# Conditioned two-layer block on 8 cores: the last quarter of the adapter weight by feature halves, FiLM tables in two operations, and a new order of work

## The chip, the cores and the metric

The kernel runs on the 8 cores of one Trainium2 chip. Each core takes 16 of the 128 sequences; no core waits for another. The time is the device time of the slowest core, in microseconds (us); a run's figure lies a little above the span of its slowest core in the profile.

## What is computed

Two layers share the conditioning vector `cond` (128 x 256). `x` is 128 x 64 x 256, all float32. Cut to what matters:

```python
# layer 0: a rank-8 adapter whose four factors come from the conditioner
h = gelu(layernorm(cond) @ W1 + b1)
a1, bb1, a2, bb2 = split(h @ W2 + b2, 4)      # each (B, 256, 8)
y = einsum('btd,bdr->btr', x, a1); y = einsum('btr,bdr->btd', y, bb1)
y = gelu(y)
y = einsum('btd,bdr->btr', y, a2); y = einsum('btr,bdr->btd', y, bb2)
x = y + x
# layer 1: attention and MLP, each behind rmsnorm and FiLM
scale, shift = split(cond @ film_w + film_b, 2)
h = rmsnorm(x, norm_w) * (1 + scale) + shift
x = x + softmax(h Wq (h Wk)^T / 16) (h Wv) Wproj      # with biases
x = x + gelu(film(rmsnorm(x)) @ mlp_w1 + b1) @ mlp_w2 + b2
```

`W2` of the conditioner (256 x 8192, 8 MB) is the largest input; `bb2` is its last quarter, and every step of layer 1 starts from the sum `y + x`.

## The kernel before

Features lie on the partitions, in `KT` = 2 halves of 128. The 1024 tokens of a core are `NCH` = 4 chunks of 256. Each engine has its own instruction list, written out by hand as a row of calls, and semaphores tie the lists together; an engine runs its list strictly in order.

**Transfers.** SyncE (SP) issues all of them on one queue: `cond`, the conditioner's weight as 16 pieces of 512 KB (`w2c_sb(m)[:, k, odd]`, for quarter `m`, half `k` of the inner dimension, and parity `odd` of the rank), `x` behind the first quarter, then the first FiLM weight (`film_raw0`), the query and key weights (`qk_sb`), the value and projection weights (`vp_in_sb`), the first MLP weight, the second FiLM weight, the second MLP weight.

**Layer 0.** `factor_open(m)` starts the sum of quarter `m` with its bias, and `factor(m, k, odd)` adds one piece with four matmuls, one for each 32-row group. ScalarE (ACT) copies the sum out (`factor_evacuate`). Quarters 0 and 2 are transposed (`a_transpose`) and contracted with the tokens (`to_rank`); quarters 1 and 3 are brought into chunk order by one matmul (`order_b`), copied out by ACT (`ordered_evacuate`), and multiplied back to features by eight matmuls (`from_rank`), which write the four banks `ps_c`. VectorE (DVE) adds `x` to each bank (`mixed(c)`, four operations of 128x512), which gives `x1[c]`. `keep_busy(n)` issues n matmuls of 128x128 whose result nobody reads.

**Layer 1.** `film_products(f)`, a copy by DVE (`film_evacuate`), `film_transpose(f)` and `make_film(f)` (four small DVE operations) give the scale and shift tables `film[f]`. `score_weights`, `value_weights` and `bias_products` fuse weights. For each chunk: `square` (ACT), `mean_square` (TensorE, PE), `inv_rms` (ACT), `gain` (GpSimd, POOL: x1 times scale), `norm_film` (DVE: times the inverse rms, then plus shift), `keys`, `values`, `score_products`, `row_max`, `exp_scores`, `normalize`, `probs_transpose`, `attend`, `attended` (which gives the input of the MLP half), and then the same norm once more with index n = 1, split into a high and a low part (`high_h2`, `low_h2`). The MLP is 16 steps `up(n)` and 16 steps `down(n)`, eight of each for a pair of chunks; `up(0)` waits for `low_h2(1)`. The MLP weights are split into high and low parts by ACT (`high`) and DVE (`low`) in the gaps of the attention part.

## Time and profile before

| | us |
|---|---|
| median of 3 runs | 125.28 (125.05 to 126.35) |
| the profiled execution's own time | 124.07 |
| its span, slowest core (core 7) | 122.3 |
| spans of all cores | 120.0 to 122.3 |
| PE busy on core 7 | 108.5 of 122.3 |

Times in the profile count from the first instruction of a core. The profiled execution took 1.21 us less than the median of the runs; 1.77 us of its own time lie around the span.

### The profile page before, as it was taken

The numbers are of one execution on the slowest core, as the hardware profiler recorded it, in microseconds if no ns is written. First come the engines' busy times: TensorE is split into PE (matmuls) and PEld (weight loads), VectorE is DVE, ScalarE is ACT, GpSimd is POOL, SyncE is SP. The second block draws the span as 40 slices with busy tenths as digits, with TensorE's granted clock in tenths as the row PEclk, the third lists the DMA queues.
The fourth block names the chain that finished last, engine by engine and source line by source line (L and its number), as shares of the span: only waits on it lengthen the run. The fifth ranks groups of instructions, "written<-read, shape, count | busy, mean of one in ns | idle before, by whom it ended". The sixth has DMA issues, their size and how long they took to land.

```text
span 122.3 us, 1896 instructions; the slowest of 8 cores (120.0 to 122.3 us)
## 1 busy us (share of the span) xinstructions
PE 108.5 (89%) x708; PEld 79.2 (65%) x708; DVE 59.5 (49%) x132; ACT 58.4 (48%) x124; POOL 13.2 (11%) x26
## 2 busy tenths in 40 slices
PE   0159969996999999999997999999999999999990
PEld 0057423341546768877786888788888888888860
DVE  1170011000111999758389999293486648262521
ACT  4502010037302789965658769694999044412000
POOL 7000000000003393000016003040000000000000
PEclk9999999999679999889999999999999999999999
DMA  2899999999999980000000000000000040000004
GB/s 84 225 280 322 301 339 331 330 339 352 350 324 350 339 301 21 5 5 0 0 0 0 5 0 0 0 0 0 0 0 0 5 172 0 0 0 0 3 0 172
DMA packets 4088, 15.15 MB, mean 124 GB/s; under 512 B 472, under 2 KB 488, under 8 KB 3696
## 3 DMA queue, kind: packets, MB, share of 16 engines
q1 hardware_dynamic: 4080, 15.04, 37.4%
q8 instruction: 5, 0.08, 0.2%
q14 instruction: 3, 0.02, 0.1%
HBM read 13.99 MB, written 1.05 MB: 123 GB/s over the span
## 4 chain that ended last, share of the span: by engine, by line
PE 70%; DMA 16%; SPq 8%; DVE 3%; issue 1%
DMA stream<-cond_w 16%; SPq L349 6%; PE ps_q L990 6%; PE ps_c L974 6%; PE ps_q L818 6%; PE ps_q L820 6%; PE ps_q L819 6%; PE ps_c L818 6%; PE ps_c L819 6%; PE ps_c L820 6%; PE ps_q L852 3%; PE ps_c L1015 2%; PE ps_c L962 2%; PE ps_q L1054 2%; PE ps_q L891 2%; PE ps_c L1000 2%
## 5 line engine op out<-in xcount | busy, mean ns | idle before, releaser
L510 ACT ACTIVATE x_sb<-ps_q,head_sb 128x512 f32<-128x512 f32 x16 | 11.0, 689 | 11.4 <-PE ps_q L820 11.4
L725 DVE TENSOR_TENSOR gelu_lo<-x_sb,gelu_hi 128x512 fp32r<-128x512 f32 x16 | 11.6, 724 | 7.1 <-ACT x_sb L510 6.1
L397 POOL TENSOR_TENSOR stream<-stream,film_sb 128x512 f32<-128x512 f32 x8 | 10.0, 1265 | 34.5 <-DVE stream L715 30.6
L891 PE MATMUL ps_q<-stream,hid 128*32 128x256 f32 x128 | 12.8, 528 | 1.0 <-DMA stream<-cond_w 1.0
L818 PE MATMUL ps_q<-h_hi,w_hi 128*128 128x512 f32 x32 | 13.0, 405 | 0.0
L820 PE MATMUL ps_q<-h_lo,w_hi 128*128 128x512 f32 x32 | 12.5, 391 | 0.0
L819 PE MATMUL ps_q<-h_hi,w_lo 128*128 128x512 f32 x32 | 12.5, 390 | 0.0
L820 PE MATMUL ps_c<-gelu_lo,w_hi 128*128 128x512 f32 x32 | 12.4, 389 | 0.0
L818 PE MATMUL ps_c<-gelu_hi,w_hi 128*128 128x512 f32 x32 | 12.4, 389 | 0.0
L819 PE MATMUL ps_c<-gelu_hi,w_lo 128*128 128x512 f32 x32 | 12.4, 389 | 0.0
L891 PEld LDWEIGHTS ps_q<-stream,hid 128*32 128x32 f32 x128 | 4.3, 143 | 7.3 <-issue 4.5
L630 DVE COPY a_sb<-ps_c 128x256 f32<-128x256 f32 x2 | 0.8, 424 | 16.2 <-PE ps_c L904 16.2
L990 PE MATMUL ps_q<-vp_sb,stream 128*128 128x257 f32 x32 | 8.2, 399 | 0.0
L974 PE MATMUL ps_c<-stream,g_sb 128*128 128x256 f32 x32 | 8.2, 400 | 0.0
L674 DVE TENSOR_TENSOR stream<-stream,film_sb 128x512 f32<-128x512 f32 x8 | 7.0, 873 | 0.3
L436 ACT ACTIVATE b_rows<-ps_q 128x256 f32<-128x256 f32 x2 | 0.8, 383 | 13.1 <-PE ps_q L891 13.1
L974 PEld LDWEIGHTS ps_c<-stream,g_sb 128*128 128x128 f32 x32 | 6.2, 197 | 1.1 <-issue 0.2
L820 PEld LDWEIGHTS ps_q<-h_lo,w_hi 128*128 128x128 f32 x32 | 6.0, 188 | 1.3
L722 DVE CAST gelu_hi<-x_sb 128x512 fp32r<-128x512 f32 x8 | 3.4, 428 | 7.1 <-PE ps_c L820 5.1
L820 PEld LDWEIGHTS ps_c<-gelu_lo,w_hi 128*128 128x128 f32 x32 | 6.0, 188 | 1.3
L818 PEld LDWEIGHTS ps_c<-gelu_hi,w_hi 128*128 128x128 f32 x32 | 6.0, 188 | 1.3
L819 PEld LDWEIGHTS ps_c<-gelu_hi,w_lo 128*128 128x128 f32 x32 | 6.0, 188 | 1.2
(128 smaller groups left out, 182.6 us busy)
## 6 DMA issues: line engine op xcount, KB each, us to landing
stream<-cond_w SPq DMA_DIRECT2D x16, 512.0 KB, 16.0
stream<-mlp_w SPq DMA_DIRECT2D x2, 1024.0 KB, 21.0
x_sb<-x_t SPq DMA_DIRECT2D x1, 1024.0 KB, 12.5
film_raw<-film SPq DMA_DIRECT2D x2, 512.0 KB, 19.1
out_t<-gz SPq DMA_DIRECT2D x4, 256.0 KB, 2.1
qk_sb<-qk_t SPq DMA_DIRECT2D x1, 512.0 KB, 19.0
vp_in_sb<-v_t_proj SPq DMA_DIRECT2D x1, 512.0 KB, 19.1
head_sb<-cond_head SPq DMA_DIRECT2D x1, 306.0 KB, 5.3
```

Of the source, the lines that this page charges most:

```text
L349: sp.dma_start(w2c_sb(m)[:, k, odd], w2c_d[m, k, odd]).then_inc(w2c_in[m][k][odd], 16)
L397: pool.tensor_tensor(per_seq(to), per_seq(x1[c]), of_film(f, 0, c), ALU.mult).then_inc(gain_done[f], 1)
L510: act.activation(gelu_f[:, n % UR, :], u_slot[n % UR][:, :], ACT.Gelu, bias=cols["mlp_b1"][:, j:j + 1]).then_inc(gelu_done, 1)
L674: dve.tensor_tensor(per_seq(h), per_seq(h), of_film(n, 1, c), ALU.add).then_inc(h_done[n], 1)
L725: dve.tensor_tensor(gelu_lo[:, n % UR, :], gelu_f[:, n % UR, :], f32(gelu_hi[:, n % UR, :]), ALU.subtract).then_inc(gelu_lo_done, 1)
L818: pe.matmul(outp, w_hi, r_hi, start=start, stop=False)
L819: pe.matmul(outp, w_lo, r_hi, start=False, stop=False)
L820: return pe.matmul(outp, w_hi, r_lo, start=False, stop=stop)
L852: last = pe.matmul(half(ps, d), lhs[:, j, d * P:(d + 1) * P], rhs[:, j, :], start=(j == 0), stop=(j == KT - 1))
L891: last = pe.matmul(factor_ps[m][32 * g:32 * g + 32, :], hid[:, k, odd, :], w2c_sb(m)[:, k, odd, g, :], start=False, stop=ends)
L974: last = pe.matmul(half(ps_c[c], e), g_sb[:, k, e * P:(e + 1) * P], h1[c][:, k, :], start=(k == 0), stop=(k == KT - 1))
L990: last = pe.matmul(v_ps[c][j], h1[c][:, k, j * P:(j + 1) * P], vp_sb[:, k, :], start=(k == 0), stop=(k == KT - 1))
```

## The change

The last quarter of the conditioner's weight is laid out by halves of the output features. Its first half comes as two transfers of 512 KB (`pairs_in` 0 and 1), its second as one of 512 KB and two of 256 KB (`ends_in`). `last_factor(h, k)` computes half `h` of the factor with eight matmuls of 128 columns per inner half, into two different banks; each half is copied, ordered (`order_half`), copied again (`ordered_half`) and multiplied back (`from_rank_half`) by itself, and `mixed(c, h)` adds `x` to one half of a chunk, 128x256 at a time. `order_half(1)` waits until all four sums of half 0 are taken (`x1_half`). `make_film` is two operations on 128x64 in place of four on 128x16, with tables of addends and factors that DVE and POOL fill at the start. The number of `keep_busy` matmuls falls from 8 to 4 (2, 1, 1 in the last quarter in place of 2, 2, 2, and none in place of 2 ahead of `up(0)`). The lists of PE, ACT and DVE stand in a new order from there to the last `down`.

The core of the diff:

```diff
@@ -343,15 +366,20 @@
         @block.sync
         def _(sp):
             sp.dma_start(cond_sb[:, :], cond_d).then_inc(cond_in, 16)
-            for m in range(4):
+            for m in range(3):
                 for k in range(KT):
                     for odd in range(2):
-                        sp.dma_start(w2c_sb(m)[:, k, odd], w2c_d[m, k, odd]).then_inc(w2c_in[m][k][odd], 16)
+                        sp.dma_start(w2c_sb(m)[:, k, odd].rearrange("p g d -> p (g d)"),
+                                     w2c_d[m, k, odd]).then_inc(w2c_in[m][k][odd], 16)
                         if (m, k, odd) == (0, 0, 0):
                             sp.dma_start(head_sb[:, :], rows_d).then_inc(head_in, 16)
                             sp.dma_start(b2_sb[:, :, :], b2_d).then_inc(b2_in, 16)
                 if m == 0:
                     sp.dma_start(x_t[:, :, :, :], x_d).then_inc(x_in, 16)
+            for n in range(3):
+                sp.dma_start(last_rows(n // KT, n % KT), w2c_pairs_d[n]).then_inc(pairs_in[n], 16)
+            for odd in range(2):
+                sp.dma_start(last_rows(KT - 1, KT - 1, odd), w2c_ends_d[odd]).then_inc(ends_in[odd], 16)
...
             def factor_evacuate(m):
                 act.wait_ge(factor_mm, m + 1)
-                to = (a_rows[0], b_rows, a_rows[1], b_rows)[m]
+                to = (a_rows[0], b_rows, a_rows[1])[m]
                 act.activation(to[:, :], factor_ps[m], ACT.Copy).then_inc(factor_out, 1)

-            def ordered_evacuate(n):
-                act.wait_ge(b_ordered, n + 1)
-                act.activation(b_sb[n][:, :], ordered_ps, ACT.Copy).then_inc(b_done, 1)
+            def factor_half(h):
+                act.wait_ge(factor_mm, 4 + h)
+                act.activation(b_rows[:, h * P:(h + 1) * P], last_ps[h], ACT.Copy).then_inc(factor_out, 1)
+
+            def ordered_evacuate():
+                act.wait_ge(b_ordered, 1)
+                act.activation(b_sb[0][:, :], ordered_ps, ACT.Copy).then_inc(b_done, 1)
+
+            def ordered_half(h):
+                act.wait_ge(b_ordered, 2 + h)
+                act.activation(b_sb[1][:, h * P:(h + 1) * P], half_ordered_ps[h], ACT.Copy).then_inc(b_done, 1)
...
             def make_film(f):
-                weight = cols["norm1_w" if f == 0 else "norm2_w"]
+
                 dve.wait_ge(derived, 4 * KT + 2)
                 dve.wait_ge(film_turned[f], 1)
-                for k in range(KT):
-                    dve.tensor_scalar(film[f][:, 0, k, :], film_ps[f][:, 0, k, 0:B], film_b1[f][:, k:k + 1],
-                                      weight[:, k:k + 1], ALU.add, ALU.mult).then_inc(film_done[f], 1)
-                    dve.tensor_scalar(film[f][:, 1, k, :], film_ps[f][:, 1, k, 0:B],
-                                      film_b[f][:, KT + k:KT + k + 1], None, ALU.add).then_inc(film_done[f], 1)
-
-            def mixed(c):
-
-                dve.wait_ge(z_mm[1], 1)
+                dve.tensor_tensor(film[f][:, :, :, :], film_ps[f][:, :, :, 0:B], per_batch(film_add[f]),
+                                  ALU.add).then_inc(film_step[f], 1)
+                dve.wait_ge(film_step[f], 1)
+                dve.wait_ge(derived, 4 * KT + 6)
+                dve.tensor_tensor(film[f][:, :, :, :], film[f][:, :, :, :], per_batch(film_mul[f]),
+                                  ALU.mult).then_inc(film_done[f], 1)
+
+            def mixed(c, h):
+
+                dve.wait_ge(z_mm[1], h + 1)
                 dve.wait_ge(x_in, 16)
-                dve.tensor_tensor(flat(x1[c]), ps_c[c][:, :], flat(x_t[:, c]), ALU.add).then_inc(x1_done, 1)
+                dve.tensor_tensor(x1[c][:, h, :], half(ps_c[c], h), x_t[:, c, h, :],
+                                  ALU.add).then_inc((x1_half, x1_done)[h], 1)
...
+            for c in range(NCH):
+                mixed(c, 0)
             film_evacuate(0)
-            mixed(0)
-            mixed(1)
+            mixed(0, 1)
             make_film(0)
+            mixed(1, 1)
+            mixed(2, 1)
             square_sum(0, 1)
-            mixed(2)
-            mixed(3)
+            mixed(3, 1)
             bias_evacuate()
             norm_film(0, 0)
+            square_sum(0, 2)
             bias_vectors()
-            square_sum(0, 2)
...
+            def last_factor(h, k):
+
+                for odd in range(2):
+                    if odd == 0 and (h, k) != (1, KT - 1):
+                        pe.wait_ge(pairs_in[h * KT + k], 16)
+                    if (h, k) == (1, KT - 1):
+                        pe.wait_ge(ends_in[odd], 16)
+                    ends = k == KT - 1 and odd == 1
+                    for g in range(R // 2):
+                        last = pe.matmul(last_ps[h][32 * g:32 * g + 32, :], hid[:, k, odd, :],
+                                         w2c_last[:, h, k, odd, g, :], start=False, stop=ends)
                 if ends:
...
+            def order_half(h):
+
+                pe.wait_ge(factor_out, 4 + h)
+                if h == 0:
+                    pe.wait_ge(gz_done, NCH)
+                else:
+                    pe.wait_ge(x1_half, NCH)
+                pe.matmul(half_ordered_ps[h], chunk_order[:, :], b_rows[:, h * P:(h + 1) * P], start=True,
+                          stop=True).then_inc(b_ordered, 1)
+
+            def from_rank_half(h):
+
+                pe.wait_ge(b_done, 2 + h)
+                if h == 0:
+                    pe.wait_ge(y_done, 2)
+                for c in range(NCH):
+                    last = pe.matmul(half(ps_c[c], h), b_sb[1][rows_of(c), h * P:(h + 1) * P], y_sb[1][rows_of(c), :],
+                                     start=True, stop=True)
+                last.then_inc(z_mm[1], 1)
...
-            factor(3, 0, 0)
             a_transpose(1)
             pe.wait_ge(const_done, 1)
             keep_busy(2)
-            factor(3, 0, 1)
+            last_factor(0, 0)
             to_rank(1)
-            factor(3, 1, 0)
-            keep_busy(2)
-            factor(3, 1, 1)
-            keep_busy(2)
-            order_b(1)
+            last_factor(0, 1)
+            order_half(0)
+            keep_busy(1)
+            last_factor(1, 0)
+            from_rank_half(0)
+            last_factor(1, 1)
+            keep_busy(1)
+            order_half(1)
             film_products(0)
-            from_rank(1)
+            from_rank_half(1)
             film_transpose(0)
             score_weights()
...
+            score_products(2)
             score_products(3)
-            pe.wait_ge(v_out, TT * (NCH - 1))
-            keep_busy(2)
```

The lists of ACT and of the MLP steps move in the same way: on ACT `square(0, 3)` goes ahead of `high(0, 0)`, `t_evacuate(0)` ahead of `high(1, 0)`, and the exponentials of chunks 2 and 3 behind `high_h2(1)`; on PE `down(0)`, `attend(2)` and `probs_transpose(2)` stand among the first `up` steps.

Three places in the lists, each before and after. The first is PE's list from the transpose of quarter 2 to the ordering matmul of the last quarter. L891 is a piece of a factor, L904 the transpose, L917 `to_rank`, L1054 `keep_busy`, L926 `order_b`, L947 `film_products`; one more piece of the last quarter stands ahead of the transpose. Before:

```order
L904 MATMUL ps_c<-chunk_order,a_rows 128x128 x2
L1054 MATMUL ps_q<-ones_f 128x128 x2
L891 MATMUL ps_q<-stream,hid 32x256 x4
L917 MATMUL ps_c<-gz,a_sb 32x256 x8
L891 MATMUL ps_q<-stream,hid 32x256 x4
L1054 MATMUL ps_q<-ones_f 128x128 x2
L891 MATMUL ps_q<-stream,hid 32x256 x4
L1054 MATMUL ps_q<-ones_f 128x128 x2
L926 MATMUL ps_c<-b_rows,chunk_order 128x256
L947 MATMUL ps_q<-film_raw,head_sb 32x128 x8
```

After, with L956 `last_factor`, L969 the transpose, L982 `to_rank`, L1137 `keep_busy`, L1008 `order_half` and L1017 `from_rank_half`:

```order
L969 MATMUL ps_c<-chunk_order,a_rows 128x128 x2
L1137 MATMUL ps_q<-ones_f 128x128 x2
L956 MATMUL ps_q<-stream,hid 32x128 x8
L982 MATMUL ps_c<-gz,a_sb 32x256 x8
L956 MATMUL ps_q<-stream,hid 32x128 x8
L1008 MATMUL ps_c<-b_rows,chunk_order 128x128
L1137 MATMUL ps_q<-ones_f 128x128
L956 MATMUL ps_q<-stream,hid 32x128 x8
L1017 MATMUL ps_c<-y_sb,b_sb 128x256 x4
L956 MATMUL ps_q<-stream,hid 32x128 x8
L1137 MATMUL ps_q<-ones_f 128x128
L1008 MATMUL ps_c<-b_rows,chunk_order 128x128
```

No piece of the last quarter stands ahead of the transpose any more. One ordering matmul has become two, the first with its multiplying back ahead of the last piece of the weight; the FiLM products and the second multiplying back follow.

The second is DVE's list from the last masking of ranks on. L637 is `own_rows`, L642 `film_evacuate`, L658 `mixed`, L649 and L651 `make_film`, L665 `square_sum`, L626 the copy of the bias rows, L671 the first operation of `norm_film`. Before:

```order
L637 TENSOR_TENSOR y_sb<-ps_c,own_c 128x256
L642 COPY film_rows<-ps_q 128x128
L658 TENSOR_TENSOR stream<-ps_c,x_sb 128x512 x2
L649 TENSOR_SCALAR film_sb<-ps_q,film_b_0,head_sb 128x16
L651 TENSOR_SCALAR film_sb<-ps_q,head_sb 128x16
L649 TENSOR_SCALAR film_sb<-ps_q,film_b_0,head_sb 128x16
L651 TENSOR_SCALAR film_sb<-ps_q,head_sb 128x16
L665 TENSOR_TENSOR row_1<-sq_1 128x256
L658 TENSOR_TENSOR stream<-ps_c,x_sb 128x512 x2
L626 COPY bias_rows<-ps_q 96x256
L671 TENSOR_TENSOR stream<-stream,rstd_0 128x512
```

After, with L679 `own_rows`, L701 `mixed`, L684 `film_evacuate`, L690 and L694 `make_film`, L709 `square_sum`, L668 the bias rows, L715 the first operation of `norm_film`:

```order
L679 TENSOR_TENSOR y_sb<-ps_c,own_c 128x256
L701 TENSOR_TENSOR stream<-ps_c,x_sb 128x256 x4
L684 COPY film_rows<-ps_q 128x128
L701 TENSOR_TENSOR stream<-ps_c,x_sb 128x256
L690 TENSOR_TENSOR film_sb<-ps_q,film_add 128x64
L694 TENSOR_TENSOR film_sb<-film_sb,film_mul 128x64
L701 TENSOR_TENSOR stream<-ps_c,x_sb 128x256 x2
L709 TENSOR_TENSOR row_1<-sq_1 128x256
L701 TENSOR_TENSOR stream<-ps_c,x_sb 128x256
L668 COPY bias_rows<-ps_q 96x256
L715 TENSOR_TENSOR stream<-stream,rstd_0 128x512
```

Four half sums now stand ahead of the copy of the FiLM products, and four more behind it.

The third is PE's list ahead of the MLP. L1008 is `probs_transpose`, L1000 `score_products`, L1015 `attend`, L966 and L962 `mean_square`, L974 `keys`, L990 `values`, L1054 `keep_busy`. Before:

```order
L1000 MATMUL ps_c<-stream 64x64 x8
L1015 MATMUL ps_c<-stream 128x128 x4
L966 MATMUL ps_c<-row_1,ones_f 128x256
L1015 MATMUL ps_c<-stream 128x128 x4
L1008 MATMUL ps_c<-ident,stream 64x64 x4
L962 MATMUL ps_c<-film_raw,ones_f 128x256 x2
L1015 MATMUL ps_c<-stream 128x128 x4
L962 MATMUL ps_c<-film_raw,ones_f 128x256 x2
L974 MATMUL ps_c<-stream,g_sb 128x256 x4
L990 MATMUL ps_q<-vp_sb,stream 128x257 x4
L1000 MATMUL ps_c<-stream 64x64 x8
L1054 MATMUL ps_q<-ones_f 128x128 x2
```

After, with L1091 `probs_transpose`, L1098 `attend`, L1057 `keys`, L1045 and L1049 `mean_square`, L1073 `values`, L1083 `score_products`:

```order
L1073 MATMUL ps_q<-vp_sb,stream 128x257 x4
L1049 MATMUL ps_c<-row_1,ones_f 128x256
L1091 MATMUL ps_c<-ident,stream 64x64 x4
L1098 MATMUL ps_c<-stream 128x128 x8
L1057 MATMUL ps_c<-stream,g_sb 128x256 x4
L1045 MATMUL ps_c<-film_raw,ones_f 128x256 x4
L1057 MATMUL ps_c<-stream,g_sb 128x256 x4
L1073 MATMUL ps_q<-vp_sb,stream 128x257 x4
L1083 MATMUL ps_c<-stream 64x64 x16
```

The keys of chunk 2 have moved behind `attend(1)`, and the transpose and `attend` of chunk 2, with the `keep_busy`, have left this stretch.

## Rows read from the trace of the kernel before

**Rows 1.** The page, the chain that ended last, shares of core 7's span.

```profile
PE 70%; DMA 16%; SPq 8%; DVE 3%; issue 1%
```

**Rows 2.** Spans and mean granted clock of two cores.

```profile
core 2: 120.0 us, clock 0.999
...
core 7: 122.3 us, clock 0.979
```

**Rows 3.** Core 2, chain that ended last: start, us, what.

```profile
33.38 0.64 PE ps_q L891 x8
...
35.87 0.56 PE ps_c L926 x2
36.43 0.57 PE ps_q L947 x16
37.01 1.07 PE ps_c L934 x16
...
38.35 1.73 PE ps_q L852 x8
...
45.06 1.06 PE ps_c L974 x4
```

**Rows 4.** Core 2, timeline of PE (start, us, instruction) in the last quarter.

```profile
28.73 0.64 PE L891 MATMUL ps_q<-stream,hid 128*32 128x256 f32 x8
...
30.54 0.44 PE L904 MATMUL ps_c<-chunk_order,a_rows 128*128 128x128 f32 x2
30.81 0.61 PE L1054 MATMUL ps_q<-ones_f 128*128 128x128 f32 x4
...
32.19 1.05 PE L917 MATMUL ps_c<-gz,a_sb 128*32 128x256 f32 x16
```

**Rows 5.** Core 2, issue and landing of the weight's last piece.

```profile
L349 SPq DMA_DIRECT2D stream<-cond_w x1: 1052/1052/1052, 16.3 to 16.3; - x1
...
DMA to landing us min/median/max: 18.2/18.2/18.2
```

**Rows 6.** Core 2, the same for the query and key weights.

```profile
L356 SPq DMA_DIRECT2D qk_sb<-qk_t x1: 1080/1080/1080, 18.7 to 18.7; - x1
...
DMA to landing us min/median/max: 18.8/18.8/18.8
```

**Rows 7.** Core 2, timeline of DVE, ACT and POOL from the last quarter to the first norms.

```profile
33.31 0.42 DVE L637 TENSOR_TENSOR y_sb<-ps_c,own_c 128x256 f32<-128x256 f32 x1 [1.87 <-PE ps_c L917]
...
36.47 0.38 ACT L440 ACTIVATE b_sb<-ps_c 128x256 f32<-128x256 f32 x1 [0.79 <-PE ps_c L926]
...
38.15 1.29 DVE L658 TENSOR_TENSOR stream<-ps_c,x_sb 128x512 f32<-128x512 f32 x2 [0.78 <-PE ps_c L934]
...
40.28 5.08 POOL L397 TENSOR_TENSOR stream<-stream,film_sb 128x512 f32<-128x512 f32 x4 [3.89 <-DVE film_sb L651]
...
43.05 1.42 DVE L674 TENSOR_TENSOR stream<-stream,film_sb 128x512 f32<-128x512 f32 x1
...
46.28 0.69 DVE L674 TENSOR_TENSOR stream<-stream,film_sb 128x512 f32<-128x512 f32 x1
```

**Rows 8.** Core 2, timeline around the attention of chunk 2 and ahead of the MLP.

```profile
61.49 1.16 DVE L706 TENSOR_TENSOR stream<-stream,row_inv 128x128 f32<-128x128 f32 x1
...
62.71 0.45 PE L1008 MATMUL ps_c<-ident,stream 64*64 64x64 f32 x8 [0.91 <-DVE stream L706]
...
69.98 0.71 PE L1054 MATMUL ps_q<-ones_f 128*128 128x128 f32 x4
```

**Rows 9.** Core 5, timeline of PE at the second FiLM products.

```profile
45.25 0.64 PE L947 MATMUL ps_c<-film_raw,head_sb 128*32 128x128 f32 x16 [0.36 <-DMA film_raw<-film]
```

**Rows 10.** Core 4, timeline of PE, last pieces of the weight and the fused weights.

```profile
30.02 1.07 PE L891 MATMUL ps_q<-stream,hid 128*32 128x256 f32 x16
...
38.26 1.89 PE L852 MATMUL ps_q<-qk_sb 128*128 128x256 f32 x8
```

**Rows 11.** Core 7, one window: busy time of each engine, granted clock, DMA share, GB/s.

```profile
31.00:35.00 4.00, 4.00 (x38) 2.26 (x38) 0.42 (x1) 0.68 (x1) 0.00 (x0) 0.57 1.02 340
```

More of the change, by code:

```diff
@@ L122, in build_program @@
         film_rows = [sb(f"film_rows{f}", [P, P]) for f in range(2)]
-        film_b1 = [sb(f"film_b1_{f}", [P, KT]) for f in range(2)]
+        film_add = [sb(f"film_add{f}", [P, 2, KT]) for f in range(2)]
+        film_mul = [sb(f"film_mul{f}", [P, 2, KT]) for f in range(2)]
         x_t = sb("x_sb", [P, NCH, KT, C])
@@ L253, in build_program @@
         film_turned = [sem(f"film{f}_turned") for f in range(2)]
+        film_step = [sem(f"film{f}_step") for f in range(2)]
         film_done = [sem(f"film_done{f}") for f in range(2)]
@@ L268, in build_program @@
         gz_done = sem("gz_done")
+        x1_half = sem("x1_half_done")
         x1_done = sem("x1_done")
@@ L387, in _ @@
             pool.memset(ones_f[:, :], 1.0).then_inc(memset_done, 1)
+            for f in range(2):
+                pool.memset(film_mul[f][:, 1, :], 1.0).then_inc(memset_done, 1)
             def gain(f, c):
@@ L780, in _ @@
             low_h2(1)
+            query_terms(2)
+            row_max(2)
             query_terms(3)
             row_max(3)
-            low(1, 3)
-            attended(2)
+            normalize(2)
             normalize(3)
-            low(0, 3)
             split_gelu(0)
             split_gelu(1)
+            attended(2)
             attended(3)
             split_gelu(2)
-            split_gelu(3)
             square_sum(1, 2)
             square_sum(1, 3)
+            split_gelu(3)
             split_gelu(4)
-            split_gelu(5)
             norm_film(1, 2)
             norm_film(1, 3)
+            split_gelu(5)
             split_gelu(6)
@@ L835, in factor_open @@
                     pe.wait_ge(factor_out, m - 1)
-                pe.matmul(factor_ps[m], sel[:, :], b2_sb[:, m, :], start=True, stop=False)
+                if m < 3:
+                    pe.matmul(factor_ps[m], sel[:, :], b2_sb[:, m, :], start=True, stop=False)
+                else:
+                    for h in range(KT):
+                        pe.matmul(last_ps[h], sel[:, :], b2_sb[:, m, h * P:(h + 1) * P],
+                                  start=True, stop=False)
             pe.wait_ge(ln_done, KT)
@@ L1099, in _ @@
             mean_square(0, 1)
+            keys(0)
+            values(0)
+            score_products(0)
             film_products(1)
-            keys(0)
             mean_square(0, 2)
-            values(0)
             keys(1)
-            score_products(0)
             values(1)
             score_products(1)
-            keys(2)
-            probs_transpose(0)
-            values(2)
-            film_transpose(1)
-            probs_transpose(1)
-            score_products(2)
-            attend(0)
-            mean_square(0, 3)
-            attend(1)
-            probs_transpose(2)
+            probs_transpose(0)
+            film_transpose(1)
+            values(2)
+            mean_square(0, 3)
+            probs_transpose(1)
+            attend(0)
+            attend(1)
+            keys(2)
             mean_square(1, 0)
-            attend(2)
             mean_square(1, 1)
@@ L1130, in _ @@
             up(3)
+            down(0)
+            attend(2)
             attend(3)
@@ L1148, in _ @@
             up(10)
+            down(8)
+            down(9)
             up(11)
             up(12)
[L1151 to L1155 removed]
             down(10)
```

139 lines of the change are left out of this document (80 added, 59 removed).

## Prediction

> **What bounds the kernel now.** I read the views in this order: the chain that ended last, the spans of the cores, PE's timeline and chain on one quiet core, then the landings of the transfers. The chain lies on PE for 70% of the span and on transfers for 16% [rows 1]: until about 35 us the core waits for the conditioner's weight, and from there to the end PE runs almost without a gap. So what counts ahead of 35 us is how soon PE gets through the last quarter, and behind it only PE's own work, and a wait where PE stands. Core 2 kept its clock, core 7 did not, and they differ by 2.3 us [rows 2]; core 7 ran from 31 to 35 us at 0.57 of the clock [rows 11], so at the lower level of 1.2 GHz for most of it: PE work of 4 x 0.57 = 2.3 us took 4, up to 1.7 us lost. I work the steps out on core 2 and carry them over.
>
> The last piece of the weight lands on core 2 at 16.3 + 18.2 = 34.5 us [rows 5], the query and key weights at 18.7 + 18.8 = 37.5 [rows 6], and `score_weights` runs from 38.35 [rows 3].
>
> **Part 1: the last quarter.** Before, a serial chain starts at PE's last piece but one (33.38 us) and ends with `from_rank` at 37.01 + 1.07 = 38.08 [rows 3]. In the new order the chain is this, from the end of quarter 2 at 28.73 + 0.57 = 29.3 us (0.57 is what such a block takes in a full queue, as L947, which also has 8 matmuls of 128 columns) [rows 3, 4]:
> - ACT's copy, 0.38 and 0.07 to start it [rows 7]: 29.75. PE is idle for it; before, `factor(3, 0, 0)` covered it.
> - transpose and `keep_busy(2)`, 30.54 to 30.81 + 0.61 = 0.88 [rows 4]: 30.6.
> - `last_factor(0, 0)` 0.57, `to_rank` 1.0 [rows 4], `last_factor(0, 1)` 0.57: 32.8. The same matmul columns as before, in twice as many instructions.
> - ACT's copy of half the width (between 0.2 and 0.38, half the row and the row [rows 7]; I take 0.3) and its start, then `order_half(0)` at half of 0.56 [rows 3]: 33.45. PE idles 0.35.
> - `keep_busy(1)` 0.3, `last_factor(1, 0)` 0.57, `from_rank_half(0)` at half of 1.07: 34.9.
> - Now DVE adds four halves. Two full sums take 1.29 [rows 7], so 0.65 each; a half is between 0.33 (half of that) and 0.42 (one operation of 128x256 by itself, L637 [rows 7]), four of them 1.3 to 1.7; I take 1.5: 36.45. PE meanwhile does `last_factor(1, 1)` and a `keep_busy` to 35.8 and then **waits 0.6 us at `order_half(1)`** for `x1_half`. Queued behind it are the FiLM products, `from_rank_half(1)` and all of layer 1.
> - `order_half(1)` 0.3, `film_products` 0.57, `from_rank_half(1)` 0.54, `film_transpose` 0.2: `score_weights` at 38.05, against 38.35.
>
> So on core 2 the part gains 0.3. The last piece of the weight is no longer what is late: DVE's sums end 1.95 us behind its landing. The two transfers of 256 KB may therefore land up to about 1 us later than one of 512 KB would, at no cost. The price of the chain from the end of quarter 2, 8.75 us, is paid in full on a core whose PE comes there late. On core 4 quarter 2 ends near 30.55 and `score_weights` started at 38.26 [rows 10]; there the new chain gives 39.3, a loss of 1.0. On core 7, which lost up to 1.7 to its clock here, it would be a gain of up to 1.7 at full clock. I take **0** for the slowest core, between a loss of 1.0 and a gain of 1.7: the clock may fall again, on this core or another.
>
> **Part 2: to the first keys.** From `score_weights` to `keys(0)` PE needed 45.06 - 38.35 = 6.71 us [rows 3]; `film_products(1)`, 0.57, now stands later, so 6.14. On cores where the second FiLM weight lands late it waited too, 0.36 on core 5 [rows 9], none on cores 2 and 7; behind `score_products(0)` that wait is gone. I take 0.2, between 0 and 0.4. DVE must have the first chunk's norm ready 6.14 us after `score_weights` starts. The table `film[0]` is ready earlier: two operations in place of four. No row has 128x64 from PSUM; between 0.15 and 0.42 each (small ones and 128x256 [rows 7]), 0.5 for both against some 0.8. So POOL's four gains, 5.08 us [rows 7], start some 1.2 us sooner behind the sums and end about 5.1 to 5.4 us behind the start of `score_weights`.
>
> The row to look at is DVE's L674 at 43.05: 1.42 us, beside 0.69 for the same operation without a gain running [rows 7]. The Trainium skill says why (SBUF — State Buffer, "SBUF: two separate sides"): VectorE and GpSimd share a pair of ports, and whichever operation starts first holds it to its end, if the DVE operation reads two SBUF inputs. By that rule the norm of chunk 0 is done at about 6.3 and `keys(0)` waits 0.2; without it the norm is done at 5.5 and nothing waits. The trace agrees with the rule. My sum takes the rows' 1.42 and 0.69 as its two bounds, 0 to 0.7 us of delay, and **0.2 lost**.
>
> **Part 3: attention.** PE's one wait here was 0.91 us ahead of `probs_transpose(2)`: `normalize(2)` took 1.16 us while a gain ran [rows 8]. That transpose now stands behind `up(1)`, `normalize(2)` behind `low_h2(1)`, and no gain runs then: **0.9 gained**. The `keep_busy(2)` ahead of `up(0)`, 0.71 by the row and 0.47 from its start to the next, is gone: **0.55 gained**. What is late next? `probs_transpose(1)` needs `normalize(1)`, which DVE now reaches only behind `low(1, 1)`, `low(1, 2)`, `query_terms(1)`, `row_max(1)`, `make_film(1)` and `low(0, 2)`. Laid out with the rows' durations, it is done 0 to 0.4 us behind the moment when PE is there: **0.2 lost**. And `low_h2(1)`, laid out in the same way behind `attended(1)`, ends about 0.6 us ahead of `up(0)`; that cover is thin, and each tenth beyond it costs a tenth.
>
> **Part 4: the MLP.** The same 96 + 96 matmuls. `down(0)` and both `attend` among the first `up` steps give ACT time for its table load and the gelus; I find no wait, as before none was there. Cost 0. The six new table fills of DVE and two of POOL at the start lie in idle time of both, ahead of the first piece of the weight. Price 0; without that cover some 0.2 us each.
>
> **Sum.** 0 (part 1) + 0.2 - 0.2 (part 2) + 0.9 + 0.55 - 0.2 (part 3) = 1.25, in round numbers **1.2 us gained**. The profiled execution would go from its own 124.07 to 122.9. It was 1.21 below the median of the runs, so for the median 125.28 the forecast is **124.1**. The best ends together: 1.7 + 0.4 + 0.9 + 0.7 = 3.7 gained; the worst: 1.0 + 0.7 + 0.4 lost against 0.9 + 0.47 gained, so 0.7 lost. They won't all meet.
>
> **Rivals.**
> - *The halves do what they are laid out for, 123.4.* If DVE's half sums take 1.3 us or the copies 0.2, and the norms are never late, part 1 gains 0.5 more on the slowest core and the new waits (0.4) are none: 1.2 + 0.7. For it: the slowest core of the profile has up to 1.7 us to win back. Against: the wait for `x1_half` stands in PE's way on every core.
> - *The waits are only moved, 125.2.* `keys(0)`, `probs_transpose(1)` and `up(0)` together wait 1.1 us more than I laid out, since DVE's list is in another order and each of the three hangs on its last few entries. For it: DVE's norms of n = 0 and 1 each stretch from 0.69 to 1.42 when a gain runs [rows 7]. Against: PE's work per chunk gives DVE more room than before.
> - *Slower, 126.8: the serial chain of part 1 at a low clock.* It has three idle places of PE (0.45, 0.35, 0.6) with half the `keep_busy` matmuls between them. If a core comes there late (as core 4) it loses 1.0, and if its clock also falls for the 3.4 us that core 7 shows [rows 11], now in work that nothing covers, 1.7 more: 125.28 - 1.2 + 2.7. It decides the sign as soon as the two cost more than 1.2 us. Against: core 2 kept its clock throughout [rows 2], and core 7's low stretch lay ahead of 35 us.
> - *It does not start early at all*, if the first half's sums are done after the last landing anyway: that is the forecast, whose part 1 is 0.
>
> **Chances.** Forecast (123.5 to 124.8) 0.47, halves 0.19, waits moved 0.20, slower 0.11, others 0.03. A change under 1%, 1.25 us here, can't be told from none by these measurements, so the line lies at 124.03 and 126.53. The forecast's range lies on both sides of the first, 0.21 and 0.26. Faster by over 1%: 0.21 + 0.19 = 0.40. Within: 0.26 + 0.20 + 0.02 = 0.48. Slower: 0.12. The range 123.0 to 126.0 holds the forecast, the moved waits and most of the first rival.
>
> **What the new profile would show.** Right: PE waits 0.4 to 0.9 us at `order_half(1)` with DVE's L701 as what ended it; `score_weights` starts within 1 us of where it did; the wait at `probs_transpose` of chunk 2 is gone, and a small one stands at chunk 1's; no gap behind `up(0)`. Wrong: no wait at `order_half(1)`, or one over 1.2; `up(0)` waiting for `low_h2`; a stretch at 1.2 GHz behind 36 us on the slowest core; the last 256 KB landing more than 1 us later than the last 512 KB did.

## The result and the profile after

| | before | changed |
|---|---|---|
| median of the runs | 125.16 us (124.97 to 126.35, 4 runs) | 123.25 us (122.72 to 123.93, 4 runs) |
| ratio | 1 | 0.986, 95% interval 0.982 to 0.990 |
| profiled execution, own time and span | 124.07, 122.3 | 123.93, 122.1 |

The changed kernel is 1.9 us faster by the medians. Measured again beside the experiments it was 1.4 us faster: 122.87 us, ratio 0.989 (0.983 to 0.994). Medians are over all runs; ratios leave out the executions in which one die of the chip ran slow. As ratios of 125.28 the two are 123.5 and 123.9, for a forecast of 124.1; the first median itself, 123.25, lies just under the 123.5 to 124.8 of the forecast and within the 123.0 to 126.0. The two profiled executions differ by only 0.14 us, since the granted clock of the new one's slowest core (core 3) was 0.50 to 0.64 between 24 and 32 us, ahead of the chain of the last quarter; so I read core 2 stage by stage. Spans and granted clocks of core 2, the slowest core and the fastest, after [rows 2]:

```profile
core 2: 120.6 us, clock 0.972
core 3: 122.1 us, clock 0.972
...
core 6: 118.9 us, clock 1.000
```

**The last quarter.** PE's timeline on core 2, after (start, busy us, line; in brackets the idle time ahead and what ended it), which answers to [rows 3, 4]:

```profile
30.73 0.64 PE L942 MATMUL ps_q<-stream,hid 128*32 128x256 f32 x8
31.88 0.44 PE L969 MATMUL ps_c<-chunk_order,a_rows 128*128 128x128 f32 x2 [0.50 <-ACT a_rows L466]
...
35.03 0.49 PE L1008 MATMUL ps_c<-b_rows,chunk_order 128*128 128x128 f32 x2 [0.40 <-ACT b_rows L470]
...
36.25 0.71 PE L1017 MATMUL ps_c<-y_sb,b_sb 32*128 32x256 f32 x8
...
38.59 0.46 PE L1008 MATMUL ps_c<-b_rows,chunk_order 128*128 128x128 f32 x2 [0.64 <-DVE stream L701]
...
40.20 0.33 PE L1036 MATMUL ps_q<-ident,film_rows 128*128 128x128 f32 x1
40.37 1.89 PE L903 MATMUL ps_q<-qk_sb 128*128 128x256 f32 x8
```

The three idle places of the forecast are there, 0.50, 0.40 and 0.64 for 0.45, 0.35 and 0.6, and what ends the last is `mixed(3, 0)`, DVE's L701, four half sums in 1.42 us. The wait stands on all eight cores. From the end of quarter 2 to `score_weights` it takes 40.37 - 31.37 = 9.0 us; counted as the prediction counts that end (0.57 for the last block) it is 9.1, for 8.75.

**To the first keys and through attention.** The same core; DVE's and POOL's rows answer to [rows 7], PE's to [rows 3, 8]:

```profile
41.31 4.78 POOL L427 TENSOR_TENSOR stream<-stream,film_sb 128x512 f32<-128x512 f32 x4 [2.63 <-DVE film_sb L694]
...
45.23 1.42 DVE L718 TENSOR_TENSOR stream<-stream,film_sb 128x512 f32<-128x512 f32 x1
```

```profile
46.04 0.62 PE L1049 MATMUL ps_c<-row,ones_f 128*128 128x256 f32 x2
46.79 1.97 PE L1057 MATMUL ps_c<-stream,g_sb 128*128 128x256 f32 x8
...
59.12 0.45 PE L1091 MATMUL ps_c<-ident,stream 64*64 64x64 f32 x8
59.50 2.05 PE L1098 MATMUL ps_c<-stream 128*128 128x128 f32 x16
61.39 1.89 PE L1057 MATMUL ps_c<-stream,g_sb 128*128 128x256 f32 x8
63.12 1.89 PE L1045 MATMUL ps_c<-film_raw,ones_f 128*128 128x256 f32 x8
64.85 1.96 PE L1057 MATMUL ps_c<-stream,g_sb 128*128 128x256 f32 x8
66.64 1.90 PE L1073 MATMUL ps_q<-vp_sb,stream 128*128 128x257 f32 x8
68.47 1.15 PE L1083 MATMUL ps_c<-stream 128*64 128x64 f32 x32
69.56 0.50 PE L864 MATMUL ps_q<-h_hi,w_hi 128*128 128x512 f32 x1
```

The norm of chunk 0 ends at 45.23 + 1.42 = 46.65, and `keys(0)` starts at 46.79, 0.13 after the block ahead of it is through: the small wait of the forecast. From there PE has no wait: `probs_transpose(1)` (59.12) comes in time, and nothing stands ahead of `up(0)`. The stretch is 69.56 - 46.79 = 22.77 us, for 25.46 before (70.45 on core 2, less 44.99).

The starts of the stages as means over the eight cores of a profile, in us ("head" is the first `a_transpose` to `score_weights`):

| kernel | head | to `keys(0)` | to `up(0)` | to the end | span |
|---|---|---|---|---|---|
| before | 22.07 | 6.99 | 25.81 | 49.55 | 121.1 |
| changed | 23.12 | 6.43 | 22.77 | 51.10 | 120.6 |
| changed, again | 22.57 | 6.42 | 22.77 | 51.20 | 119.8 |

The 25.81 holds 25.46 on cores 0 to 3 and up to 0.8 more on 4 to 7, whose granted clock was 0.89 to 0.91 between 48 and 56 us; the other profiles with the old order, of experiments 3 and 11, have 25.44 and 25.45. `probs_transpose(2)` and `attend(2)` moved from the third stage to the fourth, 1.27 us where they stood; `film_products(1)` moved from the second to the third, 0.57.

### The profile page after: what moved, and what is told of

Read it like the earlier page. It is cut to its first block, busy times and chain, and to the rows that moved or that the text cites. A ratio compares the mean times of both kernels' runs of the same rounds, so it can differ in the third digit from the quotient of the medians.

```text
span 122.1 us, 1968 instructions; the slowest of 8 cores (118.9 to 122.1 us)
## 1 busy us (share of the span) xinstructions
PE 105.3 (86%) x736; PEld 78.2 (64%) x736; DVE 57.5 (47%) x136; ACT 58.9 (48%) x126; POOL 13.1 (11%) x28
## 3 DMA queue, kind: packets, MB, share of 16 engines
HBM read 13.99 MB, written 1.05 MB: 123 GB/s over the span
## 4 chain that ended last, share of the span: by engine, by line
PE 75%; DMA 14%; SPq 5%; DVE 2%; issue 1%; ACT 1%; DVEq 0%
DMA stream<-cond_w 14%; PE ps_q L864 6%; PE ps_q L865 6%; PE ps_q L866 6%; PE ps_c L1057 6%; PE ps_c L866 6%; PE ps_c L865 6%; PE ps_c L864 6%; PE ps_q L1073 6%; PE ps_q L942 3%; PE ps_c L1098 3%; SPq L372 3%; PE ps_q L903 3%; PE ps_c L1045 2%; PE ps_c L1049 2%; PE ps_c L1083 2%
## 5 line engine op out<-in xcount | busy, mean ns | idle before, releaser
L769 DVE TENSOR_TENSOR gelu_lo<-x_sb,gelu_hi 128x512 fp32r<-128x512 f32 x16 | 11.1, 701 | 7.4 <-ACT x_sb L548 6.2
L942 PE MATMUL ps_q<-stream,hid 128*32 128x256 f32 x96 | 9.6, 532 | 1.9 <-DMA stream<-cond_w 1.9
L1057 PE MATMUL ps_c<-stream,g_sb 128*128 128x256 f32 x32 | 7.7, 384 | 0.1
L1073 PE MATMUL ps_q<-vp_sb,stream 128*128 128x257 f32 x32 | 7.6, 380 | 0.0
L942 PEld LDWEIGHTS ps_q<-stream,hid 128*32 128x32 f32 x96 | 3.1, 139 | 6.6 <-issue 3.5
L864 PEld LDWEIGHTS ps_q<-h_hi,w_hi 128*128 128x128 f32 x32 | 6.0, 188 | 1.3
L715 DVE TENSOR_TENSOR stream<-stream,rstd 128x512 f32<-128x512 f32 x8 | 5.7, 707 | 2.5 <-ACT rstd L502 2.5
```

Source lines behind the costliest of these rows:

```text
L715: dve.tensor_tensor(h, h, rstd[n][c % 2][:, :].unsqueeze(1).broadcast_to([P, KT, C]), ALU.mult).then_inc(scaled[n], 1)
L769: dve.tensor_tensor(gelu_lo[:, n % UR, :], gelu_f[:, n % UR, :], f32(gelu_hi[:, n % UR, :]), ALU.subtract).then_inc(gelu_lo_done, 1)
L864: pe.matmul(outp, w_hi, r_hi, start=start, stop=False)
L942: last = pe.matmul(factor_ps[m][32 * g:32 * g + 32, :], hid[:, k, odd, :], w2c_sb(m)[:, k, odd, g, :], start=False, stop=ends)
L1057: last = pe.matmul(half(ps_c[c], e), g_sb[:, k, e * P:(e + 1) * P], h1[c][:, k, :], start=(k == 0), stop=(k == KT - 1))
L1073: last = pe.matmul(v_ps[c][j], h1[c][:, k, j * P:(j + 1) * P], vp_sb[:, k, :], start=(k == 0), stop=(k == KT - 1))
```

## Experiments

Ratios are to the kernel before, run on the same chip in turn, with 95% intervals. The first four runs shared one set of runs of before (124.22 us), the next four another (125.37), the last four a third (125.42).

**1. The changed kernel again.** No edit.

> The changed kernel itself, so that the others of this group have it on the same chip. Expected 123.2 us, 0.986 of the kernel before; a second profile shows how much the moment at which quarter 2 ends (30.1 to 33.4 us by core in the first) changes from one execution to the next.

Measured 122.87 us, 0.989 (0.983 to 0.994).

**2. Orders and tables without the halves.** The last quarter stays whole up to `score_weights`, as before; `make_film` and all orders from there are the new ones.

```
-            last_factor(0, 0)
...
-            order_half(1)
-            from_rank_half(1)
+            factor(3, 0, 0)
...
+            order_b(1)
+            from_rank(1)
```

> The last quarter whole, as in the kernel before, up to score_weights; FiLM tables and all orders behind it as in the changed kernel. Theory A (the halves lose about 1 us by their longer chain, the orders gain more than was forecast): faster than the changed kernel by 1.0 us, 0.978 of before, and score_weights about 7.7 us behind the transpose of quarter 2 instead of 8.7. Theory B (the halves bring the gain, the orders little): 0.99 to 1.00 of before. The prediction's own figure for part 1 (0) would give 0.986, as the changed kernel.

Measured 122.90 us, 0.989 (0.984 to 0.994), with 22.77 us from `keys(0)` to `up(0)`: all of the gain. The 0.978 of theory A didn't come; 0.989 touches the range of theory B, but its reason, a gain by the halves, falls with experiment 3. The figure is that of the changed kernel. From `score_weights` to `keys(0)` it takes 6.66 us for the 6.42 of the changed kernel, so the halves give back 0.24 there.

**3. The halves alone.** The reverse: halves, with the old orders behind them and the old `make_film`.

> The other half of the change: the last quarter by halves, everything from score_weights on in the order of the kernel before, with its four-operation FiLM tables. Theory A: slower than before by 0.5 to 1.0 us, 1.004 to 1.008. Theory B: faster, 0.990. Part 1 of the prediction: 1.000. In both the wait of 0.6 us at the second ordering matmul is there.

Measured 124.67 us, 1.003 (1.000 to 1.006), 0.4 us slower. The halves bring nothing, and the orders, with the tables and the `keep_busy` that go with them, bring it all.

**4. The wait for `x1_half` taken away.** The ordering of half 1 gets columns of another bank, so it need not wait for DVE's sums; `from_rank_half(1)` waits for them.

```
-        half_ordered_ps = [ps_c[NCH - 1][:, h * C:h * C + P] for h in range(2)]
+        half_ordered_ps = [ps_c[NCH - 1][:, 0:P], ps_q[0][:, D:D + P]]
```

> The changed kernel, with the second ordering matmul writing another PSUM bank (that of keep_busy), so that it no longer waits for the four half sums; from_rank_half(1) waits for them instead. If the wait of 0.64 us at the ordering matmul is on the path: 0.6 us faster than the changed kernel, 0.981 of before, and no wait at either place. Rival: the landing of the query and key weights or the squares take its place, and the time stays at 0.986.

Measured 121.93 us, 0.984 (0.978 to 0.989), the best of all kernels here, though its interval overlaps the changed kernel's. The wait of 0.64 is gone on every core, and from the transpose of quarter 2 to `score_weights` four cores take 7.9 to 8.0 us for the 8.5 of the changed kernel. That fits the 0.6 us of the theory, but the overlap leaves it likely and not shown. On two cores most of it comes back a few blocks later; PE's timeline, core 4 of this kernel:

```profile
36.31 0.49 PE L1006 MATMUL ps_q<-b_rows,chunk_order 128*128 128x128 f32 x2
...
37.95 0.33 PE L1036 MATMUL ps_q<-ident,film_rows 128*128 128x128 f32 x1
38.89 1.99 PE L903 MATMUL ps_q<-qk_sb 128*128 128x256 f32 x8 [0.61 <-DMA qk_sb<-qk_t]
```

`order_half(1)` starts without a wait, and `score_weights` then waits 0.61 us for its own weights, which land last.

**5. Without `keep_busy(2)` ahead of `up(0)`.** The kernel before less these lines:

```
-            pe.wait_ge(v_out, TT * (NCH - 1))
-            keep_busy(2)
```

> The kernel before, without the `keep_busy(2)` ahead of `up(0)` and the wait that stood with it. The prediction priced it at 0.47 to 0.71, taken as 0.55. Theory: 0.5 us less, ratio 0.996, all of it between `keys(0)` and `up(0)`. Rival A: `up(0)` then waits for `low_h2(1)` or the values' copies, and nothing is gained (ratio 1.000). Rival B: the clock falls on more cores where PE pauses, and the kernel is slower by a few tenths.

Measured 125.00 us, 0.996 (0.992 to 1.000). That is 0.55 us by the ratio, anywhere from 0.1 to 1.0 by its interval; the trace is sharper: `keys(0)` to `up(0)` is 24.99 for 25.46, so 0.47 on every core, and nothing waits in its place.

**6. `probs_transpose(2)` moved alone.** In the kernel before:

```
             attend(1)
-            probs_transpose(2)
             mean_square(1, 0)
-            attend(2)
...
             up(1)
+            probs_transpose(2)
             up(2)
             probs_transpose(3)
             up(3)
+            attend(2)
             attend(3)
```

> The kernel before, with `probs_transpose(2)` alone taken behind `up(1)` and `attend(2)` put beside `attend(3)`; the copy of the turned rows and the sum that follow it stand later on ACT and DVE; everything else is in the old order. Theory: the stall of 0.91 us that stood ahead of `probs_transpose(2)` is gone and `attend(2)` beside `attend(3)` costs a little less, so 0.9 to 1.1 us less (ratio 0.991 to 0.993). Rival: DVE is late with `low_h2(1)` once PE no longer waits, and the stall comes back ahead of `up(0)`; then under 0.3 us is gained.

Measured 126.55 us, 1.011 (1.005 to 1.016): slower. The theory fell, and the rival was right in kind but not in place. PE, core 3 of this kernel:

```profile
61.66 1.05 PE L1015 MATMUL ps_c<-stream 128*128 128x128 f32 x8
63.02 1.13 PE L962 MATMUL ps_c<-film_raw,ones_f 128*128 128x256 f32 x4 [0.30 <-ACT film_raw L455]
65.08 1.13 PE L962 MATMUL ps_c<-film_raw,ones_f 128*128 128x256 f32 x4 [0.92 <-ACT film_raw L455]
66.55 1.97 PE L974 MATMUL ps_c<-stream,g_sb 128*128 128x256 f32 x8 [0.35 <-DVE stream L674]
```

One wait of 0.91 has become three of 1.57 together: for the squares behind `attended(0)` and `attended(1)`, and for the norm of chunk 3. `probs_transpose(2)`, `attend(2)` and the stall at them had been the cover of that work. From `keys(0)` to `up(0)` it takes 25.36 us for 25.45, so next to nothing is won, and the two blocks cost 1.44 us behind `up(0)` (50.99 for 49.55).

**7. The same with what feeds it.** `query_terms(2)`, `row_max(2)` and `normalize(2)` go behind `low_h2(1)` on DVE, and `exp_scores(2)` to `exp_scores(3)` on ACT, as in the changed kernel.

```
             attended(0)
-            normalize(2)
             attended(1)
...
             low_h2(1)
+            query_terms(2)
+            row_max(2)
             query_terms(3)
             row_max(3)
+            normalize(2)
```

> The kernel before with `probs_transpose(2)` behind `up(1)` as in the run where it moved alone, and with what feeds it moved too: `query_terms(2)`, `row_max(2)` and `normalize(2)` stand behind `low_h2(1)` on DVE, and `exp_scores(2)` ahead of `exp_scores(3)` on ACT. Theory: alone it failed because `attended(1)` stood behind `normalize(2)` on DVE, so that PE waited 0.30 and 0.92 us for the squares that follow it; with the feeders behind, both waits go, `keys(0)` to `up(0)` takes 23.6 to 23.9 us against 25.4 alone, and the kernel is 0.7 to 1.0 us faster than before (ratio 0.992 to 0.995). Rival: the waits come back in another place (keys of chunk 3 or `up(0)`), and the ratio stays above 1.000.

Measured 126.40 us, 1.011 (1.007 to 1.015). This theory fell too. PE, core 5:

```profile
62.91 1.13 PE L962 MATMUL ps_c<-film_raw,ones_f 128*128 128x256 f32 x4 [0.31 <-ACT film_raw L455]
64.38 1.13 PE L962 MATMUL ps_c<-film_raw,ones_f 128*128 128x256 f32 x4 [0.34 <-ACT film_raw L455]
66.06 1.97 PE L974 MATMUL ps_c<-stream,g_sb 128*128 128x256 f32 x8 [0.55 <-DVE stream L674]
```

DVE's order took 0.58 off the second wait, and the third grew by 0.20; three waits of 1.20 together are left, and `keys(0)` to `up(0)` takes 24.98 us. What the changed kernel has besides is `keys(2)`, 1.73 us of PE, between `attend(1)` and `mean_square(1, 0)` (61.39 in its rows above), and both `attend` in one block. That `keys(2)` is the cover is an inference from the two timelines; a kernel with it moved alone was not run.

**8 and 9. What a visit to a small tile costs.** In the kernel before and the changed one, blocks of `keys` that no wait touches took 1.72 to 1.73 us between two blocks over the full 128*128 array, 1.82 with a score block (128*64 in the rows) behind them, and 1.93 with score or transpose blocks (128*64, 64*64) on both sides. Two kernels put one small matmul behind twelve blocks of the second MLP half, over 64*64 in one and 128*128 in the other; nobody reads the result.

```
+            def small():
+                pe.matmul(ps_c[0][0:64, 0:64], ones_f[0:64, 0:64], ones_f[0:64, 0:64], start=True, stop=True)
```

> The changed kernel with one small matmul (64 rows by 64 columns of the array, 64 columns moved, float32) behind each of the 12 blocks of the second half of the MLP but the last; it goes to a bank that is free there, and its result is not used. If a change of the array's tile costs time by itself, each of the twelve costs its own duration and 0.2 us more (0.1 on the way in and out each): 12 x (0.1 + 0.2) = 3.6 us more than the changed kernel, and 2.4 more than the kernel with twelve small matmuls over the full array. Rival: only the kind of work around a small tile was slow, or fewer columns per instruction; then both kernels with twelve small matmuls take the same, about 1.2 more.

> The same twelve small matmuls over the full array (128 rows by 128 columns, 64 columns moved, float32), in the same places, result unused. Both theories: 12 x 0.1 = 1.2 us more than the changed kernel, and the blocks behind them take as long as without them.

Measured 129.13 us, 1.034 (1.028 to 1.039), over 64*64, and 127.38 us, 1.019 (1.014 to 1.024), over 128*128. PE, core 5 of each, first over 64*64:

```profile
100.10 0.32 PE L1140 MATMUL ps_c<-ones_f 64*64 64x64 f32 x2
100.36 0.50 PE L864 MATMUL ps_c<-gelu_hi,w_hi 128*128 128x512 f32 x1
...
101.95 0.32 PE L1140 MATMUL ps_c<-ones_f 64*64 64x64 f32 x2
102.20 0.50 PE L864 MATMUL ps_q<-h_hi,w_hi 128*128 128x512 f32 x1
```

and over 128*128:

```profile
101.20 0.33 PE L1140 MATMUL ps_c<-ones_f 128*128 128x64 f32 x2
101.34 0.48 PE L864 MATMUL ps_c<-gelu_hi,w_hi 128*128 128x512 f32 x1
...
102.82 0.33 PE L1140 MATMUL ps_c<-ones_f 128*128 128x64 f32 x2
102.95 0.48 PE L864 MATMUL ps_q<-h_hi,w_hi 128*128 128x512 f32 x1
```

From block to block it is 1.84 us in one and 1.61 in the other, 1.37 without: a small matmul costs 0.24 us, not my 0.1, and the **visit to another tile shape 0.23** more. The two kernels differ in the shape alone, by 2.8 us in the stage, where the first theory had 2.4 and the rival none. The stage from `up(0)` to the end says the same, 56.92, 54.15 and 51.13: (56.92 - 54.15)/12 = 0.23 each. The Trainium skill (TensorEngine Tiling (Array Packing), "Key Properties") says that a change of the tiling mode drains TensorE; these rows agree that such a change costs time, and put a price on it; that it is a drain they can't show.

**10. Two visits put back into the changed kernel.**

```
             score_products(0)
+            mean_square(0, 2)
             film_products(1)
-            mean_square(0, 2)
...
             keys(3)
+            score_products(2)
             values(3)
-            score_products(2)
             score_products(3)
```

> The changed kernel with two pairs of PE's blocks exchanged: `mean_square(0, 2)` stands between `score_products(0)` and `film_products(1)`, and `score_products(2)` ahead of `values(3)`. The same matmuls, but PE goes to small tiles of the array twice more. Theory (a visit costs 0.23 by the two kernels with twelve small matmuls): 0.4 to 0.5 us more between `keys(0)` and `up(0)`, 23.2 against 22.77, and the same in the median. Rival: a visit costs nothing among blocks of this kind, and the stretch stays at 22.77 within 0.05.

Measured 124.50 us, 0.993 (0.989 to 0.997), and 23.31 us from `keys(0)` to `up(0)`, 0.54 more than 22.77. On core 0 it runs from 45.69 to 69.00:

```profile
65.84 0.69 PE L1083 MATMUL ps_c<-stream 128*64 128x64 f32 x16
66.45 2.00 PE L1073 MATMUL ps_q<-vp_sb,stream 128*128 128x257 f32 x8
68.39 0.69 PE L1083 MATMUL ps_c<-stream 128*64 128x64 f32 x16
```

`values(3)` takes 68.39 - 66.45 = 1.94 us, and 68.47 - 66.64 = 1.83 in the changed kernel. The first exchange costs 0.20 and the second 0.34, by the starts of the blocks: four more sides at which a full-array block meets a small-tile one, some 0.1 each, and 0.13 for `score_products(2)` and `(3)`, which take 0.61 us each apart and 1.09 in a row. The same matmuls in another order cost half a microsecond. The stretch is 23.28 to 23.32 us on all eight cores.

**11. The FiLM tables alone.** The kernel before with `make_film` in two operations.

> The kernel before with the FiLM tables made in two operations instead of four, and nothing else. Theory: `film[0]` is ready 0.2 to 0.3 us sooner, POOL's gains start with it, and from `score_weights` to `keys(0)` PE doesn't wait before, so nothing: ratio 0.998 to 1.002. Rival: on cores that wait ahead of `keys(0)` the stretch is 0.2 shorter, and the median gains as much.

Measured 125.68 us, 1.004 (1.000 to 1.008): if anything a loss; the middle lies above my bound of 1.002, and the interval holds 1.000. DVE and POOL, core 0 of this kernel:

```profile
42.38 0.22 DVE L657 TENSOR_TENSOR film_sb<-ps_q,film_add 128x64 f32<-128x64 f32 x1
42.63 0.23 DVE L661 TENSOR_TENSOR film_sb<-film_sb,film_mul 128x64 f32<-128x64 f32 x1
...
43.02 4.67 POOL L404 TENSOR_TENSOR stream<-stream,film_sb 128x512 f32<-128x512 f32 x4 [3.61 <-DVE film_sb L661]
...
43.16 1.18 DVE L675 TENSOR_TENSOR row<-sq 128x256 f32<-128x256 f32 x1 [0.30 <-ACT sq L462]
```

The tables are ready sooner, POOL's gain starts at once, and DVE's sum of squares behind it takes 1.18 us, on every core, where it took 0.43 in the kernel before. The norm of chunk 0 then came late, and PE waited 0.30 us for it at `keys(0)` on four cores; on the other four it waited 0.28 to 0.83 for the second FiLM weight. How much such a sum loses depends on where in the gain it falls: in the changed kernel it starts 0.87 us behind the start of POOL's gain (42.18, for 41.31) and takes 0.45.

**12. PE kept busy in the waits for landings.** The kernel of experiment 4 with one `keep_busy` matmul ahead of seven pieces of quarters 1 and 2.

```
             for k in range(KT):
                 for odd in range(2):
+                    keep_busy(1)
                     factor(1, k, odd)
```

> The changed kernel with the bank of its own for the second half's ordering, and one `keep_busy` matmul ahead of each of seven pieces of quarters 1 and 2, where PE waits for landings. Theory: the cores that fall to half the clock between 22 and 30 us (3 or 4 of 8 in each profile, after a stretch with PE busy for 0.3 to 0.6 of it) stay at 1.00, the slowest core comes to `score_weights` 1 us sooner, and the median is 0.5 to 1.0 us below the kernel with the bank alone (ratio 0.976 to 0.980). Rival: PE is full there on some cores, the seven matmuls (0.3 us each, 2.1 in all) push quarter 2 back, and the kernel is up to 1 us slower than the one with the bank alone.

Measured 124.64 us, 0.997 (0.994 to 1.000), 1.6 us slower than with the bank alone by the ratios (0.984). Windows (sum, PE, PEld, DVE, ACT, POOL busy, granted clock, DMA share, GB/s) of core 2 with the bank alone:

```profile
24.00:28.00 4.00, 3.39 (x22) 0.98 (x22) 0.00 (x0) 0.77 (x2) 0.00 (x0) 0.50 0.99 356
```

and of core 5 with the seven:

```profile
20.00:24.00 4.00, 4.00 (x22) 1.62 (x14) 0.42 (x1) 0.00 (x0) 0.00 (x0) 1.00 0.99 322
```

By the column of the granted clock the theory came true: seven of eight cores stay at 1.00 from 20 to 40 us, where seven of eight had fallen for a while with the bank alone. But the transpose of quarter 2 came at 32.87 us as a mean of the cores, for 30.98, and PE's timeline shows where. Core 3, then core 5, of the kernel with the seven (L982 is `to_rank`, L942 a piece of a factor):

```profile
16.72 1.07 PE L982 MATMUL ps_c<-x_sb,a_sb 128*32 128x256 f32 x16 [0.52 <-DVE a_sb L672]
18.76 0.64 PE L942 MATMUL ps_q<-stream,hid 128*32 128x256 f32 x8
```

```profile
18.83 1.93 PE L982 MATMUL ps_c<-x_sb,a_sb 128*32 128x256 f32 x16 [0.52 <-DVE a_sb L672]
22.57 1.08 PE L942 MATMUL ps_q<-stream,hid 128*32 128x256 f32 x8
```

On core 5 the same blocks take nearly twice as long, as a piece also does where the column reads 0.50 (1.08 us on core 2 with the bank alone), though here it reads 1.00. `to_rank` shows it ahead of the first added matmul, and twelve of the thirteen other profiles have it on one to five cores, so the seven don't cause it. Five cores of this profile have it (2, 4, 5, 6 and 7), and their transposes come at 32.75 to 35.59; on the other three they come at 30.62 to 31.13. With the bank alone one core has it (core 4), and its transpose comes at 30.26. So the added matmuls delayed quarter 2 where PE was slow until some 23 to 28 us, since they and the pieces took nearly twice their time there, and hardly elsewhere. Why PE is slow there is open: the granted clock of the profile doesn't show it.

## Why the prediction was right, and where it was not

- **Part 1, 0: the waits were as laid out, the size was a choice.** On every core the second half's ordering waits for DVE, not for the weight. But the chain of 8.75 us measured 9.1, so the 0.3 gained on core 2 wasn't there: from 29.3 us it would reach `score_weights` at 38.4, against 38.35 in the prediction's count. And the 0 itself was picked between 1.0 lost and 1.7 gained. Experiment 3 gives 0.4 us lost (0.0 to 0.8), 2 against 1 gives no difference. The head took 22.07 to 23.37 us in the six profiles with the whole quarter (mean 22.80) and 22.44 to 23.62 in the six with halves (23.15), so a loss of some 0.35 is likely, and not shown: between the cores of one profile the head differs by 1.6 to 3.5 us.
- **Part 2: 0.2 lost at `keys(0)`, measured 0.18** (6.81 - 0.57 = 6.24 expected on core 2 without a wait, 6.42 found). The norm took its 1.42 us beside POOL's gain and was done 6.3 us behind the start of `score_weights`, as forecast. POOL's four gains ended at 5.7, later than the 5.1 to 5.4 laid out. That two table operations gain nothing by starting POOL sooner was in the sum; that they can lose was not, and experiment 11 shows it. The wait for the second FiLM weight is gone; it was worth 0.18 as a mean of the cores (6.99 for the 6.81 of those that had none).
- **Part 3, `keep_busy`: taken as 0.55, measured 0.47** in the stretch of experiment 5, the lower of the two figures that the prediction had.
- **Part 3, the stall: the time was right, the reason was wrong.** "That transpose now stands behind `up(1)` ... 0.9 gained" held in the changed kernel. But experiments 6 and 7 make just that move, with the old order around it, and are 1.3 us slower than before: PE is then early at `mean_square(1, 0)`, `mean_square(1, 1)` and `keys(3)` and waits there. I asked what is late next at `probs_transpose(1)` and `up(0)`, and not at the blocks in between, which `keys(2)`, moved behind `attend(1)`, seems to cover.
- **Part 3, 0.2 lost at `probs_transpose(1)`: did not come.** DVE had normalized 0.5 us ahead.
- **The term that was missing: visits to small tiles.** I counted the matmuls as the same work in any order. The new order has `score_products(0)` with `film_products(1)`, `score_products(1)` with `probs_transpose(0)` and `score_products(2)` with `(3)` in a row; `probs_transpose(1)` and `score_products(2)`, which stood together, are apart. That makes two visits fewer.

Behind `score_weights` core 2 took 120.0 - 38.18 = 81.82 us before and 120.6 - 40.37 = 80.23 after, 1.59 gained. The terms, block by block from the two timelines: `keep_busy` 0.47; the stall 0.91 and 0.17 of PE's own tail, which a wait lays bare; 0.45 net for blocks that are shorter, those of keys, values and scores above all (0.51), which is what two visits fewer are worth by experiments 8 and 9; less 0.18 at `keys(0)` and 0.22 for blocks that take more where they now stand (1.49 for 1.27). Together 1.60. The forecast had 1.25 there, with 0 for part 1, so 0.35 too little: 0.23 is the missing term (0.45 less 0.22), 0.18 the stall's tail, 0.2 the wait at `probs_transpose(1)` that did not come, less 0.2 for the FiLM wait, which core 2 never had, and 0.08 on `keep_busy`.

That the total comes near 1.25 (1.4 by the second measurement) is in part luck: the 0.35 too little behind `score_weights` stand against some 0.4 of loss ahead of it (experiment 3), which the forecast had at 0.

No rival came true. The first, 123.4, has a number near the result, but its reason, a gain in part 1, is refuted by experiment 3. The serial chain did come late on cores with a low clock (core 3: `score_weights` at 41.89 us), yet not often enough to take the 1.6 us back.

## What to carry to other kernels

When the order on PE changes, count how often it goes to another tile shape and back: here the same matmuls cost 0.23 to 0.27 us more for each such visit, and small-tile blocks from different chunks can stand together. When a stall goes by moving the block that waited, walk through every block between the old place and the new one and ask what its input needs: a stalled block is also the cover of what follows. Starting one engine's work sooner can slow a neighbour that touches the same memory: look at what runs beside it. And before a stretch is called full speed, compare the time of one block with the same block elsewhere: experiment 12 had the clock column at 1.00 and blocks at twice their time.
